# Sorting eight sequences by expert in three groups in place of five, with the places of the schedule chosen anew

**Trace summary.** One profiled execution on the slowest core, in us unless ns is written; L12 is line 12 of the kernel. 1 busy time (PEld: TensorE's weight loads), 2 busy tenths in 40 slices (PEclk: granted clock), 3 DMA queues, 4 the chain that ended last, 5 costly groups with the idle time before them and its releaser, 6 DMA issues.

```text
span 628.0 us, 14906 instructions
## 1 busy us (share of the span) xinstructions
PE 522.3 (83%) x4373; PEld 353.9 (56%) x4373; DVE 473.9 (75%) x1961; ACT 321.6 (51%) x773; POOL 321.8 (51%) x530
## 2 busy tenths in 40 slices
PE   6557889989989899999998898899898987795530
PEld 3212245545645488767656756766476987694520
DVE  4496889979998977988888989798636767265443
ACT  3104857756566665657755656475765443242210
POOL 5404725634698721359774753276865355325533
PEclk9785889989989999999999899899899999799785
DMA  5880322033325277563658572724148787776731
GB/s 163 234 273 21 113 62 71 26 117 89 115 75 166 73 231 223 138 211 104 198 134 211 156 207 87 205 81 119 41 132 246 231 241 220 234 210 186 213 86 49
DMA packets 80063, 94.09 MB, mean 150 GB/s; under 512 B 10224, under 2 KB 61168, under 8 KB 79984
## 3 DMA queue, kind: packets, MB, share of 16 engines
q1 hardware_dynamic: 75600, 83.96, 46.2%
q0 software_dynamic: 4096, 8.40, 4.2%
q10 hardware_dynamic: 288, 0.79, 0.5%
HBM read 70.37 MB, written 22.35 MB: 148 GB/s over the span
## 4 chain that ended last, share of the span: by engine, by line
PE 55%; DVE 16%; issue 13%; POOL 6%; ACT 4%; DMA 4%; SPq 2%; POOLq 0%; DVEq 0%; ACTq 0%
PE ps L1174 17%; PE ps L1080 10%; PE ps L1186 9%; PE ps L1036 8%; DVE sums L1256 6%; POOL yg L853 3%; ACT probs L895 3%; PE ps L1091 2%; PE ps L1022 2%; DVE gate L1381 2%; DVE acc L1399 1%; PE ps L1158 1%; DVE negmax L1256 1%; PE ps L1029 1%; POOL probs L831 1%
## 5 line engine op out<-in xcount | busy, mean ns | idle before, releaser
L1256 DVE CUSTOM_DVE_ANT_0 sums<-ps,mask_sb 128x384 bf16<-128x384 f32 (+3 forms) x512 | 217.8, 484 | 33.2 <-PE ps L1036 32.8
L895 ACT ACTIVATE probs<-ps 128x512 f32<-128x512 f32 x320 | 171.0, 604 | 58.1 <-PE ps L1036 56.8
L831 POOL TENSOR_SCALAR_AFFINE_SELECT probs<-probs 128x256 f32<-128x256 f32 (+1 forms) x320 | 112.3, 364 | 147.6 <-ACT probs L895 142.0
L1036 PE MATMUL ps<-stack 64*128 64x512 bf16 (+3 forms) x1024 | 121.3, 314 | 24.4 <-DMA stack<-parts_scratch 7.7
L1174 PE MATMUL ps<-xgT,w_tile 128*128 128x128 f32 x792 | 110.6, 287 | 20.6 <-issue 15.2
L1174 PEld LDWEIGHTS ps<-xgT,w_tile 128*128 128x128 f32 x792 | 99.8, 199 | 29.8 <-issue 24.0
L1381 DVE SCALAR_TENSOR_TENSOR gate<-th,ps 128x256 f32<-128x256 f32 x131 | 54.7, 418 | 63.2 <-ACT th L959 61.7
L959 ACT ACTIVATE th<-ps 128x256 f32<-128x256 f32 x131 | 50.5, 385 | 86.2 <-PE ps L1174 82.7
L1080 PE MATMUL ps<-probs,va 128*32 128x512 f32 (+3 forms) x1024 | 85.7, 480 | 5.4 <-POOL probs L831 3.9
L1036 PEld LDWEIGHTS ps<-stack 64*128 64x128 bf16 x1024 | 43.8, 96 | 80.8 <-issue 15.6
L853 POOL DMA_INDIRECT yg<-rows_out,slot x64 | 61.5, 960 | 36.1 <-issue 14.4
(11 more groups left out here) (108 smaller groups left out, 603.3 us busy)
## 6 DMA issues: line engine op xcount, KB each, us to landing
w_tile<-in_experts SPq DMA_DIRECT2D x99, 384.0 KB, 3.8
stack<-parts_scratch SPq DMA_DIRECT2D x106, 128.0 KB
rows_out<-y_routed SPq DMA_DIRECT2D x99, 64.0 KB
parts_scratch<-parts SPq DMA_DIRECT2D x16, 384.0 KB
xg<-rows_in SPq DMA_DIRECT2D x21, 256.0 KB
rows_in<-zeros SPq DMA_DIRECT2D x2, 1472.0 KB, 11.0
x_t<-in_x SPq DMA_DIRECT2D x8, 256.0 KB, 3.1
x_r<-in_x SPq DMA_DIRECT2D x8, 256.0 KB, 3.3
```

Source lines behind the costliest of these rows:

```text
L831: pool.affine_select(out=area, in_=area, compare_op=ALU.is_ge, fill=0.0, base=0, pattern=pattern, channel_multiplier=-1).then_inc(masked, 1)
L895: act.activation(probs[:, (s * NB + v) % PRING, :], bank("scores", s, v), ACT.Exp, scale=SCALE)\
L1036: return pe.matmul(into[:, at:at + width], here[:, stationary, at_s:at_s + P], here[:, moving, at_m:at_m + width], start=True, stop=True)
L1256: ins = dve.tensor_tensor_reduce(sums[:, use % 2, at:at + w], bank("max", s, u)[:, at:at + w], mask_sb[:, S - w:S], -1.0, 3.0e38, ALU.add, ...
```

**Timings so far.**

| what | value |
|---|---|
| median of 3 runs | 625.72 us (620.08 to 628.11) |
| profiled execution, its own time | 629.85 us |
| its span in the profile | 628.0 us |
| TensorE matmul (PE) busy | 522.3 us, 83% |
| VectorE (DVE) busy | 473.9 us, 75% |
| ScalarE (ACT) busy | 321.6 us, 51% |
| GpSimd (POOL) busy | 321.8 us, 51% |
| mean granted TensorE clock | 0.927 |
| HBM read, written | 70.37 MB, 22.35 MB |
| chain of waits that ended last | PE 55%, DVE 16%, issue 13%, POOL 6% |

**Computes.**

```python
x = _layernorm(x + attention(x, Wq, Wk, Wv, Wo))          # per sequence, causal, softmax
xf = x.reshape(-1, d)                                     # 4096 tokens
logits = xf @ router_w.T + experts_bias
rw, sel = jax.lax.top_k(logits, 2)                        # the two experts of each token
rw = jax.nn.softmax(rw, axis=-1)
cw = (one_hot(sel, E) * rw[..., None]).sum(axis=1)
g = jnp.einsum('td,edh->teh', xf, w1)
u = jnp.einsum('td,edh->teh', xf, w3)
moe_out = jnp.einsum('te,teh,ehd->td', cw, silu(g) * u, w2)
x = _layernorm(x + moe_out + shared_out)
```

**Modification.**

`SORTED` goes from five rows to three: [0, 1], [2, 3, 4] and [5, 6, 7], so that the tiles are 23, 31 and 31. All values of `AT` and `LATER` are others. The gather names the part of the buffer that its group fills, since groups in the same buffer now differ in size.

```diff
-SORTED = [[0, 1], [2, 3], [4, 5], [6], [7]]
+SORTED = [[0, 1], [2, 3, 4], [5, 6, 7]]
...
-          count=-21.0, rank=6.22, scatter=17.87, scatter_step=0.06, shared=12.74, shared_step=2.41, routed=32.73,
-          margin=1.5, apart=0.36, T=-2.05, tanh=2.03, glu=0.68, down=1.08, stored=4.0, weight_late=7.4, gather=6.73,
-          gather_step=2.44, combine=-1.3, lull_from=-11.19, lull_to=16.8, lull=1.63, routed_last_but_one=-0.76,
-          routed_last=-11.25, apart_last=2.76, gather_last=17.6, gather_step_last=0.08, combine_last=-35.06)
+          router=-0.47, weights=27.04, load_residual=-23.4, load_x=-65.62, x_T=-51.42, project0=-50.94,
+          project1=-52.44, rope=-53.86, rest=-45.8, low=-61.73, store_parts=4.33, stack0=-64.12, stack1=-27.85,
+          rows0=-30.59, maxima0=-24.38, count=-23.22, rank=17.14, scatter=24.17, scatter_step=0.07, shared=17.8,
+          shared_step=4.22, routed=51.12, margin=1.45, apart=0.67, T=-4.27, tanh=-14.22, glu=-33.49, down=1.86,
+          stored=4.39, weight_late=38.65, gather=8.04, gather_step=2.64, combine=-3.96, lull_from=-14.16,
+          lull_to=13.98, lull=0.98, routed_last_but_one=-0.85, routed_last=-5.21, apart_last=3.28, gather_last=11.91,
+          gather_step_last=0.36, combine_last=-35.59)
...
-         -0.8, ("pe", "v"): 0.57, ("pe", "values"): 4.57, ("pe", "x1_T"): -6.02, ("pe", "x_T"): 1.31, ("pool",
+         2.06, ("dve", "count"): -13.36, ("dve", "glu"): -4.74, ("dve", "heads_T"): 7.17, ("dve", "ln1"):
+         "weights"): 25.17, ("pe", "T"): 15.0, ("pe", "count"): 16.43, ("pe", "down"): -11.35, ("pe", "gate"):
+         46.02, ("pe", "heads_T"): -0.47, ("pe", "max_pair"): 1.42, ("pe", "max_rows"): 3.94, ("pe", "out"):
...
                 pool.indirect_dma_start(
-                    out=yg[:, t, r, :], out_offset=None, in_=rows_out[g % 2],
+                    out=yg[:, t, r, :], out_offset=None, in_=rows_out[g % 2][0:TILES[g] * P, :],
                     in_offset=bass.IndirectOffsetOnAxis(ap=slot[:, r, s, t:t + 1], axis=0)).then_inc(gathered[s % 2], 16)
```

More of the change, by code:

```diff
@@ new lines @@
+SORTED = [[0, 1], [2, 3, 4], [5, 6, 7]]
+AT = dict(routed0=-0.22, routed1=-14.66, routed2=0.6, stay=0.32, values=0.22, v=8.09, rows1=-14.64, maxima1=2.67,
+          heads_T0=-0.03, heads_T1=4.47, out_T=6.61, out=-74.22, ln1_stats=-8.17, ln1=12.35, x1_T=-22.13,
+          router=-0.47, weights=27.04, load_residual=-23.4, load_x=-65.62, x_T=-51.42, project0=-50.94,
[5 more added lines that the diff above has]
+          gather_step_last=0.36, combine_last=-35.59)
@@ new lines @@
+LATER = {("act", "T"): -16.91, ("act", "down"): 2.87, ("act", "out"): -28.66, ("act", "rest"): 20.93, ("act", "rope"):
+         -2.67, ("act", "stack_first"): 3.76, ("act", "tanh"): -4.21, ("act", "v"): -16.03, ("act", "values"):
+         -38.96, ("act", "weights"): 20.61, ("act", "x1_T"): 13.77, ("act", "x_T"): 29.94, ("dve", "combine"):
+         2.06, ("dve", "count"): -13.36, ("dve", "glu"): -4.74, ("dve", "heads_T"): 7.17, ("dve", "ln1"):
+         -0.79, ("dve", "ln1_stats"): -33.45, ("dve", "ln2"): 2.37, ("dve", "ln2_stats"): 0.22, ("dve",
+         "low"): -40.14, ("dve", "max"): 0.19, ("dve", "max_rows"): -17.48, ("dve", "project"): -6.85, ("dve",
+         "rank"): -12.36, ("dve", "rest"): -9.07, ("dve", "rope"): -19.62, ("dve", "router"): -6.05, ("dve",
[4 rows of a table added]
+         ("pool", "gather"): 2.1, ("pool", "ln1"): -20.59, ("pool", "ln2"): -17.14, ("pool", "low"): -10.31,
+         ("pool", "rest"): -16.25, ("pool", "rope"): 3.04, ("pool", "scatter"): -0.66, ("pool", "scores"):
+         -12.36, ("pool", "shared_rows"): 3.4, ("sp", "load_residual"): 16.68, ("sp", "load_rows"): -5.72,
+         ("sp", "load_x"): -9.76, ("sp", "maxima"): -48.61, ("sp", "out_rows"): 16.95, ("sp", "stack"): -6.16,
+         ("sp", "store_parts"): 26.92, ("sp", "store_rows"): 7.37, ("sp", "weight"): -15.1}
```

**Predicted.** TensorE was taken to set the pace until the last tile, then an unshared drain. 625.7 us less 29 to 32 for tiles plus 29 to 30 for drain gives 623 to 626; less 3 for places, 622 us, range 602 to 646.

**Effect.** The kernel now needs 2.7% more time.

The changed kernel takes 642.03 us (median of 10 runs, 637.51 to 643.91), against 625.65 us in the same measurement for the kernel before: a ratio of 1.0268, 95% interval 1.0230 to 1.0306. It is slower by 16 us. The profiled execution took 641.25 us, with a span of 639.5 us; the one of before took 629.85 us, 4 us above its own median, so that the two traces lie 11.5 us apart and not 16.

A forecast was written before the change was run, and what follows sets the result against it.

The forecast's parts named there:

- no change or a small gain: Whole kernel: within 2% of the time before had chance 0.42, faster by over 2% 0.33, slower by over 2% 0.25.
- TensorE sets the pace until the last tile: From attention's end at about 485 us: 53 expert-tile steps in 120 us on TensorE, then a drain no engine shares.
- the drain grows by 29 to 30 us: Behind the last tile: two more sequences through the one buffer `yg`, 14.6 us each, add 29 to 30 us.
- 14 tiles are worth 29 to 32 us on the path: Expert tiles on TensorE: removing 14 of 99 saves 25 to 29 us of TensorE, 32 us at the tail's pace.
- the pace of the tail: After attention's last score work: 53 steps of an expert tile each in 120 us, 2.26 us a step.
- the lower bound: The tiles' saving in the sum: 29 of 29 to 32 us, from about 2.05 us of TensorE a tile with transpose.
- tiles of the middle group can fill the time of the last group's 24 scatters: Before the last group's tiles: scatters grow from 10.9 to about 31 us, filled if enough middle-group tiles are kept back.
- the 30 to 40 I had asked for: End of attention: must come some 30 to 40 us earlier so that middle-group tiles can fill the scatter time.
- the new places save 3 us: Tail: the new places may take a few us of TensorE's 28 us idle time; 3 us taken off.
- The danger I had named as the way to the slower side: Before the last group's tiles: middle-group tiles run out before 24 scatters land, TensorE waits 20 us, kernel ends at 645 us.
- the sum: Whole kernel: 625.7 - 29 to 32 + 29 to 30 gives 623 to 626 us, with 3 us taken off for places.

**Why the prediction was wrong.**

The main cause of the measured outcome: putting three sequences instead of one into the last group leaves their gathers, combines and norms behind the last expert tile, one after the other through one buffer, at 14.9 us each. The time from the last tile to the end grew from 24.2 to 56.9 us, while 14 tiles less ended the tiles only 21.2 us earlier. With 16 of the last 24 gathers left out the kernel took 624.3 us, 17.7 less than with them and the same as the kernel before; with a second gather buffer a sequence took 11.1 us in place of 14.9 and the kernel 635.3 us.

The forecast was 622 us, in a range of 602 to 646; 642.0 us was measured. The range held it, but no change or a small gain was called the likeliest case, and the kernel is 2.7% slower. Point by point:

- That TensorE sets the pace until the last tile and a drain without it follows is borne out. No matmul ran in the last 57 us.
- That the drain grows by 29 to 30 us was nearly right. Two more periods of 14.9 us are 29.8 us; the traces show 32.7. The other 3 us come after the last norm, where the last store and the end of the program took 6.3 us in place of 3.0.
- That 14 tiles are worth 29 to 32 us on the path was the first mis-sized term. The last tile came forward by 21.2 us, or by 25.6 us when the old and the new groups are compared under the same places. The 32 us was the pace of the tail, 2.26 us a step, and so let each tile take a share of TensorE's idle time with it. It did not: under the same places the matmuls' busy time fell by 28.6 us (526.6 to 498.0), which is near the 29 us of the lower bound, and the idle time up to the last tile rose by 3.0 us (81.6 to 84.6). The pace itself was read from mixed steps: 43 of the 53 were of expert tiles (342 gate and up matmuls, eight a tile), the others of the shared expert, which loads neither weights nor rows. In the changed kernel the 31 tiles of the last group went at 2.47 us each (76.4 us / 31). How much of that is due to transfers was not tested.
- That tiles of the middle group can fill the time of the last group's 24 scatters held. The new places let attention end 48 us earlier, more than the 30 to 40 I had asked for, and tiles ran on TensorE until 3.0 us before the scatters' 34 us were over. The prediction had no term for the 6.8 us behind them in which the rows land and are loaded. Together TensorE waited 9.8 us, from 496.4 us on. With the new groups under the old places the wait was 29.7 us and the kernel took 668 us. The danger I had named as the way to the slower side, 20 us of waiting and 645 us, came at half its size, and 642 us came about even so.
- That the new places save 3 us by taking some of TensorE's idle time was wrong in sign, measured on the old groups. With the five old groups the new places took 634.1 us, a ratio of 1.0105 (1.0058 to 1.0152), about 7 us more than the old ones. The idle time up to the last tile was the same (81.6 us in place of 81.5); the same 4373 matmuls took 4.3 us longer, at a granted clock of 0.917 in place of 0.927, and the last tile ended at 608.2 us instead of 603.8.

The step that failed is thus the sum, in two of its terms: the saving by the tiles, read as their number times the pace of the tail (29 to 32 us, where 25.6 were measured), and the saving by the places (3 us, where they cost about 7). The drain, put at 29 to 30 us, added 3 more on the same side. With what was measured under the same places it reads 625.7 + 7 for the places - 26 for the tiles + 32 for the drain, 639 us, where 642 were measured. The split depends on its order: under the old places the new groups cost 42 us, and the new places then win back 26.

What stays open is how much of the loss the 9.8 us hole is. With 16 of the scatters left out the kernel took 642.4 us, but the hole stayed at 9.7 us, because GpSimd's list held the last scatters behind additions that wait for the shared expert. Other variants with the same 85 tiles say that it need not be worth its length. With the groups in the order three, three, two there is no such hole (the longest wait, 7.8 us, is for VectorE's `hid`), and TensorE is idle for 84.1 us up to the last tile (579.2 less 495.0 of busy time), against 84.6 with the hole of 9.8; with the second buffer a hole of 15.5 us goes with 86.9 us of idle time, and under the old places a hole of 29.7 us with 106.2.

The drain was not set by the last group's size alone, either. With groups of three, three and two under the same tables the kernel took 638.8 us, 3 us less and not 15 (and the 3 are not clear of noise): a sequence of the middle group was still waiting to be gathered when the tiles ended, since one late combine in VectorE's list had kept GpSimd idle for 17.4 us.

**What to carry to other kernels.**

Fewer, larger groups save padded tiles in a stretch where all engines work, and pay at the end of the last group, where one chain runs alone. Price both per item before choosing the last group's size: here each tile brought the last tile forward by 1.8 us (25.6 us for 14), and each sequence behind it cost 14.9 us. Price a removed tile by its busy time and not by its share of the span, until something shows that the idle time goes with it. Where a serial chain through one buffer ends the program, count in the trace how many items are behind the last tile, not how many the grouping allows; a second buffer, which lets them overlap, gave 6.8 us here. A table of places found for one grouping is worth testing on the other, both ways: here it was worth 26 us with three groups and cost 7 with five.

**What the runs showed of the hardware.**

An indirect DMA of 128 rows of 512 bytes holds GpSimd for 0.95 us and the next follows 0.30 us later, so eight take 9.8 us. The starts lie 1.25 to 1.26 us apart both among the tiles (465 to 479 us, in a stretch that moved 213 GB/s) and in the drain, where the transfers moved only 47 GB/s: there the eight gathers of a sequence go by their issue and not by bytes. The last gather of the changed kernel starts at 624.50 us and its row says 0.95 us, but the combine that needs its data starts at 627.01 us. The Trainium skill (Perfetto Trace Analysis, section DMA Instruction — SWDGE (GPSIMD)) says that the end the profiler shows for such a DMA is when its descriptors are written, not when the data have moved; the trace agrees, with 1.6 us between the two.

The granted clock in the drain is 0.51, near the lower of its two levels (1.2 GHz of 2.4), after TensorE had stopped; it costs nothing there. In the hole it was 0.57, and in the 5 us behind it, from 506 us on, 0.50. The first 16 gate and up matmuls there took 3.78 us, where 16 of the same took 1.95 us at 547.8 us, at a granted clock of 1.00; so these matmuls took 1.8 us more, which comes on top of the hole:

```profile
507.02 3.78 PE L1175 MATMUL ps<-xgT,w_tile 128*128 128x128 f32 x16
...
547.83 1.95 PE L1175 MATMUL ps<-xgT,w_tile 128*128 128x128 f32 x16
```
